# The opening of a fused attention and mixture-of-experts kernel, rearranged

### What is the reference?

```python
def _L0_xattn_ref(x, cross_input, Wk, bk, Wq, bq, Wv, bv, Wck, bck, Wcq, bcq, Wcv, bcv, Wp, bp):
    B, T, TC, C, CC, H = (2, 256, 64, 128, 64, 16)
    D = C // H
    ...
    att = jnp.einsum('bhqd,bhkd->bhqk', q, k) * scale
    att = jnp.where(causal[None, None], att, -jnp.inf)
    y = jnp.einsum('bhqk,bhkd->bhqd', jax.nn.softmax(att, axis=-1), v)
    qc = _heads(x @ Wcq + bcq)
    kc = _heads(cross_input @ Wck + bck)
    vc = _heads(cross_input @ Wcv + bcv)
    attc = jnp.einsum('bhqd,bhkd->bhqk', qc, kc) * scale
    y = y + jnp.einsum('bhqk,bhkd->bhqd', jax.nn.softmax(attc, axis=-1), vc)
    return y.transpose(0, 2, 1, 3).reshape(x.shape[0], T, C) @ Wp + bp
...
x = x + jnp.tanh(g_xattn[0]) * _L0_xattn_ref(_layernorm(x, axis=-1), ctx_512, ...)
x = x + jnp.tanh(g_ffn[0]) * _L0_ffn_ref(_layernorm(x, axis=-1), ...)   # 8 experts, the best 2 of each token
return x
```

### What was edited?

- The cross keys of group 0 are loaded in two parts, columns 0 to 1023 and the rest, each with its own semaphore. The units of group 0 are ordered so that all units of the first two key ranges come first.
- The context of batch element two gets its own place (a piece of `probs`) instead of following batch one's context into `ctx_in`. Its later keys are written to a piece of `up_lo`, their raw values to `y_tok` and `ctx_in`.
- The bias of the values is added by TensorE with a one-row multiply, and ScalarE copies the result; VectorE added it before. GpSimd, and no longer VectorE, forms the low parts of the own queries and keys of batch one.
- Of the 13 context value chunks of batch one, 4 are made ahead of the units and 9 among them. The projections of batch two come later among the units, and no chunk is left behind the shift.
- Three units of group 1 (`AHEAD`) are multiplied ahead of the transpose of the first shift, and 12 instead of 9 are worked before the steady loop.
- GpSimd waits for the first shift before it forms the low parts of the later keys; the loads of the keys of groups 2 and 3 are issued ahead of the store of the shift, the store of the later keys behind it.

```diff
 DMA = 16
-EARLY = 9
+EARLY = 12
 WARM_UP = 24
-WARM_FROM, WARM_LAST = 28, 4
+WARM_FROM, AHEAD, WARM_LAST = 28, 3, 3
 CROSS, SELF = 0, 1
...
     UNITS = [("cross", qt, i, kc) for i in range(GROUP) for qt in range(2) for kc in range(QUARTERS)]
+    FIRST_UNITS = [("cross", qt, i, 2 * half + kc) for half in range(2) for i in range(GROUP) for qt in range(2) for kc in range(2)]
+    HALF = 1024
+    assert 2 * QW <= HALF
     OWN_UNITS = [("self", qt, i, 0) for qt in range(2) for i in (0, 2)]
-    CROSS_UNITS, UNITS = UNITS, UNITS + OWN_UNITS
+    CROSS_UNITS, UNITS = UNITS, FIRST_UNITS + OWN_UNITS
     NU = len(UNITS)
...
         return (UNITS if n == 0 else MIXED_UNITS)[u]
-    HEAD_UNITS = 2 * QUARTERS
+    HEAD_UNITS = 4
...
                 [1, 1, 1, 1, 1, 1, 1, 0, 3], [1, 0, 0, 0, 1, 1, 1, 1, 3]]
-    FIRST_UNITS_IN = [[2, 2, 2, 2, 2, 1, 2, 1, 3], [2, 2, 2, 2, 1, 1, 0, 0, 3]]
+    FIRST_UNITS_IN = [[2, 1, 2, 1, 2, 1, 2, 1, 3], [2, 1, 1, 1, 1, 1, 1, 1, 3]]
     assert len(UNITS_IN) == PER_GROUP and sum(sum(counts) for counts in UNITS_IN) == NU
...
-    RING = [("unit", 0, u) for u in range(NU)] + [("shift", 0, 0)] + [("unit", 1, u) for u in range(EARLY)]
+    RING = [("unit", 0, u) for u in range(NU)] + [("unit", 1, u) for u in range(AHEAD)] + [("shift", 0, 0)]
+    RING += [("unit", 1, u) for u in range(AHEAD, EARLY)]
     for phase in range(PHASES):
...
+        first_row = y_t[:, 0:P]
         ps_s = psum("ps_s", [P, BANKS, 512])
...
-        later_k = probs_flat[:, 0:2 * KEYS].rearrange("p (a n) -> p a n", a=2)
-        later_q = xn[:, 0:2, :].rearrange("p t c -> p (t c)")
+        later_k = up_lo[:, 1:NE, :].rearrange("p e h -> p (e h)")[:, 0:2 * KEYS].rearrange("p (a n) -> p a n", a=2)
+        ctx_of = [ctx_in, probs_flat[:, 0:TC]]
+        later_raw = [y_tok[:, 1, :, :].rearrange("p t c -> p (t c)")[:, 0:T]]
+        later_raw += [ctx_in[:, n * 512:min((n + 1) * 512, TC)] for n in range(-(-TC // 512))]
+        raw_q = [xn[:, 2 * b:2 * b + 2, :].rearrange("p t c -> p (t c)") for b in range(B)]
         TR, HW = B * T, M * B * T
...
-        LATER_AT = [2, 8, 11, 14, 16]
+        LATER_AT = [9, 11, 13, 15, 17]
+        FIRST_CV = 4
         assert len(LATER_AT) == len(LATER_COLS)
...
-        CV_AT = list(range(18, 30))
+        CV_AT = list(range(19, 32))
+        assert len(CV_AT) == NCH
...
                 for a, part in enumerate(KEY_PARTS):
-                    if done is kx_in[0] and a == 2 and cols.start == T:
+                    if done is first_keys_in and a == 2:
+                        sp.wait_ge(ck_lo, HALF // 512)
+                    if done is kx_in[0] and a == 2:
                         sp.wait_ge(ck_lo, NCK)
...
                     sp.wait_ge(cv_ps, B * NCV)
+                    sp.wait_ge(later_lo, len(LATER_COLS))
                 else:
...
             sp.dma_start(ctx_in[0:CK, :], ctx_t[0]).then_inc(ctx_loaded[0], DMA)
-            sp.wait_ge(ctx_loaded[0], DMA)
             sp.dma_start(wb[:, :], w["wb"]).then_inc(wb_in, DMA)
             sp.dma_start(fb[:, :], w["fb"]).then_inc(fb_in, DMA)
+            sp.wait_ge(ctx_zeroed, 1)
+            sp.dma_start(ctx_of[1][0:CK, :], ctx_t[1]).then_inc(ctx_loaded[1], DMA)
             sp.wait_ge(q_rows_zeroed, 1)
...
             load_query_rows(0, slice(CROSS, CROSS + 1), cross_rows_in)
+            sp.wait_ge(ck_hi, HALF // 512)
+            load_keys(0, slice(T, T + HALF), first_keys_in)
             sp.wait_ge(ck_hi, NCK)
-            load_keys(0, slice(T, KEYS), kx_in[0])
-            for b in range(1, B):
-                sp.wait_ge(cv_ps, NCV)
-                sp.dma_start(ctx_in[0:CK, :], ctx_t[b]).then_inc(ctx_loaded[b], DMA)
+            load_keys(0, slice(T + HALF, KEYS), kx_in[0])
             sp.wait_ge(qk_lo, 1)
...
             load_queries(1)
+            for g in range(2, GROUPS):
+                load_keys(g, slice(0, KEYS), kx_in[g])
+            store_shift(0)
+            load_queries(2)
             for n, cols in enumerate(LATER_COLS):
                 sp.wait_ge(later_lo, n + 1)
-                sp.dma_start(k_rows[:, :, cols], later_k[:, :, cols]).then_inc(later_k_stored, DMA)
-            store_shift(0)
-            for g in range(2, GROUPS):
-                load_keys(g, slice(0, KEYS), kx_in[g])
-            load_queries(2)
+                sp.dma_start(k_rows[:, :, cols], later_k[:, :, cols].bitcast(F32)).then_inc(later_k_stored, DMA)
             load_weights(0)
...
                     if u == 0:
+                        pe.wait_ge(first_keys_in, 3 * DMA)
+                    if u == GROUP * HEAD_UNITS:
                         pe.wait_ge(kx_in[0], 3 * DMA)
...
                 k0, k1 = n * 512, min((n + 1) * 512, TC)
-                pe.matmul(bank[:, 0:k1 - k0], wc[:, 0:C], ctx_in[:, k0:k1], start=True, stop=True).then_inc(ck_ps, 1)
+                pe.matmul(bank[:, 0:k1 - k0], wc[:, 0:C], ctx_of[b][:, k0:k1], start=True, stop=True).then_inc(ck_ps, 1)
...
                 keys = P if ch < NCH - 1 else TAIL
-                mm = pe.matmul(bank[0:keys, at * C:(at + 1) * C], ctx_in[:, ch * P:ch * P + keys],
+                mm = pe.matmul(bank[0:keys, at * C:(at + 1) * C], ctx_of[b][:, ch * P:ch * P + keys],
                                wc[:, C:2 * C], start=True, stop=True)
...
             qk_job(0, *a_bank[2])
-            for ch in range(NCH):
-                cv_chunk(0, ch, *s_bank[ch // 4 % BANKS])
             pe.wait_ge(wb_in, DMA)
+            pe.wait_ge(row_set, 2)
             after_read("m", v_done, 1)
             for t in range(SUB):
-                mm = pe.matmul(ps_m[:, t * C:(t + 1) * C], xn_t[:, t * P:(t + 1) * P], wv, start=True, stop=True)
+                cols = ps_m[:, t * C:(t + 1) * C]
+                pe.matmul(cols, xn_t[:, t * P:(t + 1) * P], wv, start=True, stop=False)
+                mm = pe.matmul(cols, first_row, bv_row, start=False, stop=True)
             mm.then_inc(v_ps, 1)
+            for ch in range(FIRST_CV):
+                cv_chunk(0, ch, *s_bank[ch // 4 % BANKS])
...
                     keep_warm()
+                if FIRST_CV + u < NCH:
+                    cv_chunk(0, FIRST_CV + u, *s_bank[(FIRST_CV + u) // 4 % BANKS])
                 if u == LATER_AT[0]:
...
                     cv_chunk(1, ch, *s_bank[(CV_BANK + ch // 4) % BANKS])
-            shift_job(0)
-            for u in range(EARLY - GROUP):
+            for u in range(AHEAD):
                 unit(1, u)
                 keep_warm()
-                for ch in range(len(CV_AT), NCH) if u == 2 else ():
-                    cv_chunk(1, ch, *s_bank[(CV_BANK + ch // 4) % BANKS])
+            shift_job(0)
+            for u in range(AHEAD, EARLY - GROUP):
+                unit(1, u)
+                keep_warm()
             for _ in range(WARM_LAST):
...
                 act.wait_ge(qk_ps, 2)
-                act.activation(later_q, bank[:, 0:T], ACT.Identity, bias=bias[:, 0:1])
+                act.activation(raw_q[1], bank[:, 0:T], ACT.Identity, bias=bias[:, 0:1])
                 act.activation(q_parts[:, 1, 0, SELF, :], bank[:, 0:T], ACT.Identity, bias=bias[:, 0:1])
-                act.activation(later_k[:, 1, 0:T], bank[:, T:2 * T], ACT.Identity, bias=bias[:, 1:2])
-                act.activation(later_k[:, 0, 0:T].bitcast(F32R), bank[:, T:2 * T], ACT.Identity, bias=bias[:, 1:2]
+                act.activation(later_raw[0], bank[:, T:2 * T], ACT.Identity, bias=bias[:, 1:2])
+                act.activation(later_k[:, 0, 0:T], bank[:, T:2 * T], ACT.Identity, bias=bias[:, 1:2]
                                ).then_inc(later_hi, 1)
...
                 cols = LATER_COLS[n]
-                act.activation(later_k[:, 1, cols], bank[:, 0:cols.stop - cols.start], ACT.Copy)
-                act.activation(later_k[:, 0, cols].bitcast(F32R), bank[:, 0:cols.stop - cols.start], ACT.Copy).then_inc(later_hi, 1)
+                act.activation(later_raw[n], bank[:, 0:cols.stop - cols.start], ACT.Copy)
+                act.activation(later_k[:, 0, cols], bank[:, 0:cols.stop - cols.start], ACT.Copy).then_inc(later_hi, 1)
...
                 act.wait_ge(qk_ps, 1)
+                act.activation(raw_q[0], bank[:, 0:T], ACT.Identity, bias=bias[:, 0:1])
                 act.activation(q_parts[:, 0, 0, SELF, :], bank[:, 0:T], ACT.Identity, bias=bias[:, 0:1])
+                act.activation(k_parts[:, 1, 0:T], bank[:, T:2 * T], ACT.Identity, bias=bias[:, 1:2])
                 act.activation(k_parts[:, 0, 0:T].bitcast(F32R), bank[:, T:2 * T], ACT.Identity, bias=bias[:, 1:2]).then_inc(qk_hi, 1)
...
             act.activation(ffn_gate[:, :], ffn_gate_in, ACT.Tanh).then_inc(ffn_gate_set, 1)
+            act.wait_ge(v_ps, 1)
+            for b in range(B):
+                a = act.activation(v[b][:, NCH:NCH + 2, :, 0:D],
+                                   ps_m[:, b * 2 * C:(b + 1) * 2 * C].rearrange("p (t h d) -> p t h d", h=H, d=D), ACT.Copy)
+            a.then_inc(v_done, 1)
             for n in range(NCV):
...
```

(70 more changed lines are left out.)

### What does the profiler show before the change?

How to read it: one execution, slowest core, us unless ns; L and a number is a source line. 1 busy time by engine, 2 the same in 40 slices (tenths; PEclk the granted TensorE clock), 3 DMA queues, 4 the chain that set the end, 5 groups by cost and what they waited for, 6 DMA issues and landing times.

```text
span 288.8 us, 5368 instructions; the slowest of 8 cores (285.6 to 288.8 us)
## 1 busy us (share of the span) xinstructions
PE 273.9 (95%) x1983; PEld 185.5 (64%) x1983; DVE 213.5 (74%) x570; ACT 185.4 (64%) x366; POOL 118.0 (41%) x129
## 2 busy tenths in 40 slices
PE   8979969999999999999999999999999879999993
PEld 2466945566766766666675666675455679888882
DVE  6369987998987988888887999896010266647985
ACT  1345305466855876677576666686999748978870
POOL 5296940641940850680690393050230060001451
PEclk9999989999999999999999999999999999989988
DMA  5176859203004103302400600300320000080001
GB/s 126 47 152 135 195 103 182 82 1 111 1 2 150 60 0 109 101 0 83 133 0 4 206 0 3 82 2 2 83 75 0 0 2 0 5 268 23 1 2 36
DMA packets 8693, 18.56 MB, mean 64 GB/s; under 512 B 1743, under 2 KB 4528, under 8 KB 8666
## 3 DMA queue, kind: packets, MB, share of 16 engines
q1 hardware_dynamic: 8666, 18.21, 24.5%
HBM read 11.07 MB, written 2.18 MB: 46 GB/s over the span
## 4 chain that ended last, share of the span: by engine, by line
PE 79%; DVE 15%; ACT 3%; issue 1%; POOL 0%; DVEq 0%; ACTq 0%; POOLq 0%
PE ps_s L507 19%; PE ps_y L586 16%; PE ps_a L553 10%; DVE max_x L1063 9%; PE ps_m L553 4%; PE ps_m L758 3%; PE ps_a L691 3%; PE ps_a L692 3%; PE ps_a L695 3%; PE ps_s L724 2%; PE ps_s L722 2%; PE ps_s L721 2%; ACT probs L899 1%; DVE kx L1140 1%; PE ps_a L559 1%
## 5 line engine op out<-in xcount | busy, mean ns | idle before, releaser
L1063 DVE TENSOR_REDUCE max_x<-ps_a 128x1 f32<-128x400 f32 (+1 forms) x188 | 98.1, 564 | 11.4 <-PE ps_a L553 10.8
L899 ACT ACTIVATE probs<-ps_s 128x512 f32<-128x512 f32 x154 | 81.1, 612 | 26.5 <-PE ps_s L507 26.0
L507 PE MATMUL ps_s<-q,kx 128*128 128x512 f32 x223 | 92.0, 426 | 0.1
L553 PE MATMUL ps_a<-kx,q 128*128 128x400 f32 (+1 forms) x188 | 67.5, 377 | 3.1 <-DMA kx<-k_parts 2.0
L507 PEld LDWEIGHTS ps_s<-q,kx 128*128 128x128 f32 x223 | 41.1, 188 | 23.9 <-ACT probs L899 11.2
L1373 POOL TENSOR_SCALAR q<-q_rows,head_mask 128x512 fp32r<-128x512 f32 (+1 forms) x32 | 47.0, 1485 | 17.0 <-DMA q_rows<-q_parts 17.0
L553 PEld LDWEIGHTS ps_a<-kx,q 128*128 128x128 f32 x188 | 35.9, 191 | 12.7 <-DVE max_s L1067 4.3
L1063 DVE TENSOR_REDUCE max_x<-ps_m 128x1 f32<-128x400 f32 (+1 forms) x68 | 38.4, 565 | 6.4 <-PE ps_m L553 6.4
L899 ACT ACTIVATE k_parts<-ps_s 128x512 f32<-128x512 f32 x69 | 36.4, 614 | 9.4 <-PE ps_s L507 9.2
L586 PE MATMUL ps_y<-probs,v 128*9 128x256 f32 (+1 forms) x576 | 37.0, 380 | 0.1
L1384 POOL TENSOR_SCALAR_AFFINE_SELECT probs<-probs 128x512 f32<-128x512 f32 x11 | 7.0, 637 | 71.7 <-ACT probs L899 71.7
(11 more groups left out here) (199 smaller groups left out, 427.2 us busy)
## 6 DMA issues: line engine op xcount, KB each, us to landing
ctx_in<-in_ffn_w SPq DMA_DIRECT2D x8, 512.0 KB, 4.3
kx<-k_rows SPq DMA_DIRECT2D x12, 232.1 KB, 3.0
kx<-k_parts SPq DMA_DIRECT2D x9, 232.1 KB, 4.6
k_rows<-probs SPq DMA_DIRECT2D x3, 512.0 KB, 7.6
q_rows<-q_parts SPq DMA_DIRECT2D x21, 64.0 KB, 2.7
q<-gate_rows SPq DMA_DIRECT2D x2, 512.0 KB, 5.9
probs<-gate_rows SPq DMA_DIRECT2D x2, 512.0 KB, 7.6
ctx_in<-in_ctx_t SPq DMA_DIRECT2D x2, 406.5 KB
```

Of the source, the lines that this page charges most:

```text
L507: pe.matmul(out, chunk, rows, start=True, stop=True).then_inc(scores_ready, 1)
L553: mm = pe.matmul(out[:, 0:width], q_n[:, i, CROSS, qt * P:(qt + 1) * P], kx[:, g, k0:k0 + width], start=True, stop=True)
L899: act.activation(out, score_banks[score_bank(number)].rearrange("p (i n) -> p i n", n=width), ACT.Exp, scale=SCALE).then_inc(exp_done, 1)
L1063: nc.vector.tensor_reduce(out, src, AX_X, ALU.max).then_inc(unit_reduced, 1)
```

### How fast was the old version?

| what | value |
| --- | --- |
| time, median of 3 runs | 290.18 us (289.33 to 290.22) |
| the profiled execution's own time | 290.61 us |
| span of its slowest core (core 3) | 288.8 us |
| spans of all cores | 285.6 to 288.8 us |
| busy TensorE, VectorE, ScalarE, GpSimd | 273.9, 213.5, 185.4, 118.0 us |
| mean granted clock of core 3 | 0.981 |
| the chain that ended last | TensorE 79%, VectorE 15%, ScalarE 3% |

### What was predicted before the run?

The prediction took VectorE to bound the kernel where the change acts, in an unbroken chain to the first shift. Gains of 2.1 + 1.3 + 0.4 = 3.8 us, less 0.2 us, gave 290.2 - 3.6 = 286.6 us, range 284.4 to 289.0.

### What happened to the run time?

Faster: a run takes 1.4% less time than it did.

The changed kernel takes 286.14 us, the kernel before 290.05 us beside it (medians). The ratio of the comparable runs is 0.9863, 95% interval 0.9836 to 0.9889: 4.0 us less. One of the five runs of the changed kernel took 292.18 us, with cores 4 to 7 at a lower granted clock, and is left out of the ratio. Run again later, the same pair gave 0.9869 (0.9843 to 0.9896).

The account below looks back on a forecast made before the run.

Parts of the forecast that it names:

- The start: Ahead of the units of group 0: first reduction near 20.0 instead of 22.1 us, a gain of 2.1 us.
- The same pace over 36 units: From first reduction to first shift: the 36 units keep their pace of about 0.48 us each.
- Between the first shift and the first exponential: Behind the first shift: bridging units, no context chunks left and key transfers no longer following the shift store save 1.3 us.
- Three more early units: Second group, 46 to 60 us: three more units reduced early relieve this stretch by perhaps 0.4 us.
- GpSimd's silence: At the first shift: GpSimd staying quiet during 0.7 us of small operations is worth nothing.
- The way to the other side: GpSimd's postponed work delays the third group's query spread and weight loads, TensorE waits: 291.5 us; chance of slower 0.06.
- the clock term: Part of the 1.3 us behind the first shift: TensorE's idling and 0.66 granted clock in 41 to 46 us slowed it.
- extra warm-up and bias multiplies: Added TensorE matmuls, no place named: they cost 0.2 us, taken off the summed gain of 3.8 us.

### Why was the prediction right in its sum and wrong in some of its terms?

Forecast were 286.6 us and a gain of 3.6 us; measured are 286.14 us and 3.9 to 4.0 us. Below, the first reduction is VectorE's first on the units of group 0, a shift is the last VectorE operation on a group's maxima (the first shift is that of group 0), and the first exponential is ScalarE's first behind the first shift. Where no core is named, a figure is the mean of the eight cores of one profile.

The main cause of the measured gain is twofold. The first exponential starts 2.28 us earlier (42.72 instead of 45.00 us), because VectorE begins its reductions 2.23 us earlier and no core's clock halves any more between the first shift and the first exponential; it had on four of eight. And three units more are worked ahead, so that the third shift follows the first exponential 1.55 us sooner. Together this is 3.83 us at the third shift, and it stays to the end.

With the start alone, everything behind the first shift arranged as before, the kernel took 287.34 us where the full change took 285.94 and the kernel before 289.70: a gain of 2.1 to 2.4 us, and 1.4 to 1.7 for the rest. The earlier start itself is less than that: at the first shift this kernel was 1.35 us ahead, and much of the remainder is that one core and not four had fallen to half clock behind it. Cores with a mean granted clock of 0.998 or more, so without a fall on the way, say the same: their spans were 285.0 us before, 283.75 with the start alone and 282.2 with the full change, so 1.3 us are the start and 1.6 the rest. These cores gain 2.8 us and the slowest one 4, and what lies between goes with the clock.

- **The start, forecast 2.1 us.** Right: the first reduction came 2.23 us earlier in the mean of the cores. With the keys loaded whole again it came 1.4 us later than in the changed kernel; the other 0.8 us are left for the query spread, which no longer waits for the value bias, and the shorter list of chunks. Those two were not parted.
- **The same pace over 36 units.** Wrong by 0.6 us: from the first reduction to the first shift it was 18.61 us before and 19.24 after. The batch-two projections now meet the units from 23 to 28 us, and TensorE feeds VectorE late: three reductions start 0.12, 0.25 and 0.25 us behind the pace of 0.48 us. So of the start's 2.23 us only 1.60 reach the first shift.
- **Between the first shift and the first exponential, forecast 1.3 us.** Right on the slowest cores, too high in the mean. It took 5.5 to 5.7 us on the four cores whose clock had halved there and 4.05 on the four others; afterwards 4.1 on all. In the mean it is 0.7 us, and the slowest core sets the time. With no unit ahead of the transpose of the first shift the clock halved on four cores again, the third shift came 1.5 us later and the kernel took 287.35 us.
- **Three more early units, forecast 0.4 us: this step failed in size.** With 9 instead of 12 units worked before the steady loop, the missing ones dealt out behind it as before, the first exponential stayed where it was and the third shift came 1.35 us later; cores at full clock throughout ended 1.5 us later. That is 3 x 0.48 us. I had taken VectorE's relief for a partial one because TensorE is also nearly full there. In fact both idle only 0.4 to 0.6 us between the first exponential and the second shift, and a unit worked ahead is gone from both queues, so it is worth its whole duration. Which of the two sets the pace there is not shown. In the kernel's time only 0.4 us of it can be seen, since the slowest core of the changed kernel loses time to the clock elsewhere; that this is also the figure forecast is luck.
- **GpSimd's silence, priced at nothing: this step failed.** Against the kernel before it gains indeed nothing, since there GpSimd had ended its spread of the queries before the two shift operations (at 39.4 us on the slowest core, a microsecond ahead of them), and they took 0.17 us each. But I judged it alone. The earlier start and the new order bring GpSimd's subtractions right onto the shift: with its wait taken out, two operations of 16 elements took 1.19 and 1.18 us, the first three units of the next group ran out under them, TensorE's clock halved on all eight cores, and the kernel took 289.32 us. It doesn't bring the gain; it keeps 3.1 of the 3.9 us from being lost.
- **The way to the other side, GpSimd's postponed work delaying the third group's queries.** It did not come about: that spread starts at 46.65 us, in the kernel before at 53.08, and from the third shift on every group takes what it took before.

The sum fits because errors cancelled, and that is luck. Stretch by stretch the gain is 2.23 (to the first reduction) - 0.63 (to the first shift) + 0.68 (to the first exponential) + 1.39 (to the second shift) + 0.16 (to the third) = 3.83 us: the pace and the mean of the clock term are lower than forecast, the early units higher. The 0.2 us taken off for extra warm-up and bias multiplies were measured by no run.

### What carries over to other kernels?

When an engine's start moves, check what other engines now do beside its short operations; a wait that costs nothing in the old schedule can be worth more than the move in the new one. Where no engine idles to speak of in a stretch (here 0.4 to 0.6 us of 15), an item moved ahead into an idle time was worth its full 0.48 us. And a wait of TensorE isn't priced by its length alone: those of 2.1 to 3.3 us here came with 3.4 or 6.8 us at half clock, often on some cores only, and the slowest core is the time. A part can so look cheap in the kernel's time (9 early units, 0.4 us) and cost 1.5 us on every undisturbed core.

### What did the hardware show?

- The granted clock fell to its lower level, 1.2 of 2.4 GHz, at or just behind idle times of TensorE of 2.1 us (four of eight cores in one kernel, one of eight in another), 2.5 to 2.6 us (four of eight, in the kernel before ahead of the transpose and again ahead of the first unit with whole keys) and 2.3 to 3.3 us (eight of eight, GpSimd not quiet). Of the 1.5 to 1.95 us ahead of the first unit in the kernel before, one core of eight fell, from 21.8 us, behind 1.85 us. At the 1.0 to 1.3 us that the split keys leave there none fell, on the 48 cores of six profiles. Cores with the same idle time and the same program differ, so the cores of one run differ in speed by it.
- Falls late in the kernel make much of the scatter between cores: in the second profile of the changed kernel, cores 1, 6 and 7 had 6.8 us at half clock from about 228 us and spans of 284.1 to 284.3 us, cores 3, 4 and 5 had none there and 282.1 us, although their third shifts lay within 0.6 us. No idle time like those above precedes them: between 205 us and these falls TensorE's longest is 0.61 us, on cores that fell and cores that did not. Their cause is open.
- A VectorE operation that reads and writes SBUF stretched from 0.17 to 1.19 us beside GpSimd's subtractions, while reductions from PSUM kept 0.48 us apart even beside GpSimd's spreads. It also happens without the experiment, in the second shift, beside GpSimd's subtraction for the weight split: 1.13 and 1.14 us on cores 2 and 5 of the kernel before, 1.18 us on core 4 of the changed kernel.
